# A decoder layer on eight cores: the low parts of context and projection weights move from GpSimd to VectorE

**Profiler page.** The page is one execution under the profiler, slowest core; times in us unless marked ns, Lnnn a source line. Parts: engine busy times, 40 slices in busy tenths (PEclk is TensorE's granted clock), DMA queues, the critical chain, the costliest instruction groups (busy, mean ns, idle before and its releaser), DMA issues.

```text
span 115.4 us, 3132 instructions; the slowest of 8 cores (109.9 to 115.4 us)
## 1 busy us (share of the span) xinstructions
PE 101.9 (88%) x1349; PEld 75.8 (66%) x1349; DVE 54.6 (47%) x140; ACT 70.5 (61%) x118; POOL 25.8 (22%) x27
## 2 busy tenths in 40 slices
PE   6675999999999999999999999999999666997910
PEld 2142989958986889878877777777777435344810
DVE  4006288908840415003222444458695592773851
ACT  4012177832667357669949998899999994004700
POOL 8914808990001710700000000000000000160010
PEclk9999999999999999999999999999999985599999
DMA  1999999999840000000000000000000000000001
GB/s 47 158 286 312 255 325 305 207 213 321 310 180 3 0 6 0 0 3 6 0 0 6 0 6 6 0 6 0 6 6 0 6 0 0 0 0 0 6 0 40
DMA packets 3419, 8.71 MB, mean 75 GB/s; under 512 B 478, under 2 KB 1486, under 8 KB 3150
## 3 DMA queue, kind: packets, MB, share of 16 engines
q1 hardware_dynamic: 3336, 8.46, 26.3%
q10 hardware_dynamic: 70, 0.06, 0.1%
HBM read 8.40 MB, written 0.11 MB: 74 GB/s over the span
## 4 chain that ended last, share of the span: by engine, by line
PE 61%; issue 12%; ACT 7%; DVE 7%; DMA 6%; POOL 2%; SPq 1%; POOLq 1%; DVEq 0%
PE SC L589 14%; PE W L560 10%; PE W L563 9%; PE A L563 9%; DMA craw<-in_ctx_in 6%; PE A L608 6%; PE A L560 5%; ACT P L766 5%; POOL small L884 2%; PE A L623 2%; ACT down_raw L757 2%; PE SC L483 1%; ACT up_raw L757 1%; DVE chi L893 1%; PE SC L517 1%
## 5 line engine op out<-in xcount | busy, mean ns | idle before, releaser
L766 ACT ACTIVATE P<-SC,mbias,mscale 125x896 f32<-125x896 f32 x24 | 26.2, 1096 | 1.7 <-PE SC L589 1.3
L1056 DVE TENSOR_SCALAR P<-P 125x896 f32<-125x896 f32 x24 | 15.0, 627 | 25.4 <-ACT P L766 25.2
L589 PE MATMUL SC<-qbd,kst 64*125 64x224 f32 x192 | 24.3, 373 | 0.1
L589 PEld LDWEIGHTS SC<-qbd,kst 64*125 64x125 f32 x192 | 16.3, 183 | 2.6 <-issue 0.7
L861 POOL TENSOR_TENSOR clo<-craw,chi 128x1000 fp32r<-128x1000 f32 x5 | 11.7, 2346 | 19.0 <-ACT chi L741 17.1
L608 PEld LDWEIGHTS A<-P,v 125*32 125x32 f32 x768 | 10.9, 109 | 7.6 <-issue 5.6
L608 PE MATMUL A<-P,v 125*32 125x56 f32 x768 | 14.4, 216 | 1.1 <-DVE P L1056 1.1
L884 POOL TENSOR_TENSOR small<-small,neg_half 128x1 f32<-128x1 f32 x4 | 2.2, 555 | 59.1 <-DVE small L1095 50.1
L629 PE MATMUL SC<-warm_w 128*128 128x512 bf16 x34 | 11.3, 498 | 1.1 <-DVE warm_w L940 1.1
L724 ACT ACTIVATE kst<-W,kc 128x500 f32<-128x500 f32 x8 | 5.4, 680 | 6.2 <-PE W L560 6.0
L727 ACT COPY v<-W 125x256 f32<-125x256 f32 x12 | 4.5, 376 | 7.0 <-PE W L563 6.8
(11 more groups left out here) (183 smaller groups left out, 174.5 us busy)
## 6 DMA issues: line engine op xcount, KB each, us to landing
craw<-in_ctx_in SPq DMA_DIRECT2D x6, 500.0 KB, 7.5
up_raw<-in_w_up SPq DMA_DIRECT2D x1, 1024.0 KB, 13.5
down_raw<-in_w_down SPq DMA_DIRECT2D x1, 1024.0 KB, 16.1
rl<-in_rows_late SPq DMA_DIRECT2D x1, 640.0 KB, 10.7
wo<-in_w_o SPq DMA_DIRECT2D x2, 256.0 KB, 6.9
w<-in_w_first SPq DMA_DIRECT2D x1, 384.0 KB, 5.3
re<-in_rows_early SPq DMA_DIRECT2D x1, 320.0 KB, 9.4
wv_raw<-in_w_v SPq DMA_DIRECT2D x1, 256.0 KB, 6.4
```

Of the source, the lines that this page charges most:

```text
L589: mm = te.matmul(SC[0:CT, t % 2, h, QUAD * r:QUAD * r + QUAD], kst[b][rows_h, r, CT * i:CT * i + CT], qbd[b][rows_h, r, :, :], start=r == ...
L766: se.activation(P[t % PR][:, :].rearrange("p (a n) -> p a n", a=2), SC[0:CT, t % 2, :, 0:HQ], ACT.Exp, bias=mbias[:, t:t + 1], scale=mscal ...
L1056: ve.tensor_scalar(P[t % PR][:, :], P[t % PR][:, :], EXP_MAX, EXP_MIN, ALU.min, ALU.max).then_inc(p2_clip, 1)
```

**Old kernel.**

- time, median of 3: 117.03 us (116.97 to 117.13)
- profiled execution: 117.21 us, span 115.4 us on the slowest core
- TensorE matmul busy: 101.9 us (88%)
- VectorE busy: 54.6 us (47%)
- ScalarE busy: 70.5 us (61%)
- GpSimd busy: 25.8 us (22%)
- low parts of chunks on GpSimd (L861): 5, 11.7 us, 2346 ns each

**Computes.**

```python
k = _nan_clean(proj(at, Wk, bk, T))      # at: context, (16, 1500, 256)
v = _nan_clean(proj(at, Wv, bv, T))      # proj: y = x @ W.T + b
scores = jnp.einsum('bhsd,bhtd->bhst', q, k) / scale
...
probs = jax.nn.softmax(scores, axis=-1)
ctx = jnp.einsum('bhst,bhtd->bhsd', probs, v)
```

**Patch.** The low parts are no longer made on GpSimd. VectorE makes them with the same instruction, at set points of its queue; the semaphores stay.

```diff
         @block.gpsimd
-            def split_weights(i):
-                ...
-            def split_low(n):
-                ...
-            split_weights(0)
-            split_low(1)
-            split_weights(1)
-            split_low(2)
             ge.wait_ge(negm_ready, 1)
             ge.tensor_tensor(drop[:, :, :], spread(negm[:, :], 1, NH), spread(dh, 2, SEQ), ALU.mult)\
               .then_inc(drop_ready, 1)
-            split_low(3)
             ge.wait_ge(x_in, 16)
             ge.tensor_tensor(xb[:, :], xt[:, :], re[:, R_BO1:R_BO1 + D], ALU.add).then_inc(xb_ready, 1)
-            split_low(4)
             ...
-            split_low(5)
         @block.vector
+            def split_low(n):
+
+                ve.wait_ge(chi_ready, n + 1)
+                if n >= CS:
+                    ve.wait_ge(piece_ready, chunk_end(n - CS))
+                ve.tensor_tensor(clo[:, n % CS, :, :], craw[:, n % CR, :, :], chi[:, n % CS, :, :].bitcast(F32),
+                                 ALU.subtract).then_inc(clo_ready, 1)
+
+            def weights_low(i):
+
+                hi, lo, r = ((wv[0], wv[1], wv_raw), (wk[0], wk[1], wk_raw))[i]
+                ve.wait_ge(whi_ready, i + 1)
+                ve.tensor_tensor(lo[:, :, :].rearrange("p k n -> p (k n)"), r,
+                                 hi[:, :, :].rearrange("p k n -> p (k n)").bitcast(F32), ALU.subtract)\
+                  .then_inc(wlo_ready, 1)
             ...
+            weights_low(0)
             split(0)
             ...
+            split_low(1)
             ve.wait_ge(re_in, 16)
             ...
             route(0)
+            weights_low(1)
             ve.wait_ge(set_zero, 3)
             for part in range(1, 6):
                 route(part)
             ...
                                  spread(spread(dj, 2, HD), 1, NKV), ALU.mult).then_inc(vbd_ready, 1)
 
+            split_low(2)
             for j in range(2):
                 ve.wait_ge(s1_ready, j + 1)
             ...
+            split_low(3)
             ve.wait_ge(mask_in, 16)
             ...
             ve.tensor_copy(pT[:, 4:8, :].rearrange("p g n -> p (g n)"), S[1]).then_inc(pTb_copied, 1)
 
+            split_low(4)
             ve.wait_ge(o1_ready, 1)
             ...
             queries(0)
             queries(1)
+            split_low(5)
```

**Outcome.** Change in run time: +4.6%.

The kernel after takes 122.55 us (median of 4, 121.57 to 123.09) against 117.08 us (116.97 to 117.32) before: ratio 1.0455, 95% interval 1.0368 to 1.0543. It is 5.5 us slower. The eight spans are now 117.4 to 120.9 us; before they lay between 109.9 and 115.4. The profile before is of core 7, the one after of core 0, the slowest of each.

A forecast was written before the change was run, and what follows sets the result against it. The prediction took a nearly unbroken chain of TensorE pieces to bound the kernel up to about 78 us. It summed 117.03 + 1.1 (chunk 2) + 2.1 (chunk 3) + 0.15 (start) to near 120.4 us, range 119.3 to 121.8.

The forecast's parts named there:

- TensorE's wait is paid in full: Up to about 78 us the chain is nearly unbroken TensorE pieces, so any wait there counts in full.
- The rival: The 3 us shift is taken up in the ScalarE-paced stretch after 78 us, VectorE is freed: 117.0 us; faster 0.05.
- What a low part costs on VectorE: One chunk's low part takes 1.20 us on VectorE, about half of GpSimd's 2.35 us.
- the gain from freeing it of GpSimd: VectorE's negm step of 1.14 us, seemingly waiting on GpSimd's chunk 2, should fall by about 0.9 us.
- The second wait: TensorE waits another 2.1 us for chunk 3's low part, there at 31.2 us behind the last score subtraction, wanted at 29.1.
- The first wait: TensorE waits 1.1 us at chunk 2's first piece: third product due at 22.8 us, low part ready at 23.9.
- What the waits cost behind them: Behind the waits for chunks 2 and 3, later work only moves by the waits; no further cost is added.
- the sum: Whole kernel: 117.03 + 1.1 (chunk 2) + 2.1 (chunk 3) + 0.15 (start), near 120.4 us.

**Why the forecast had the direction and not the size.**

The forecast was 120.4 us (119.3 to 121.8) and the measured time 122.55, so the loss was 5.5 us where 3.3 was forecast. The main cause is that the low parts of context chunks 2 and 3 stand too late in VectorE's queue: TensorE waits for them twice, 2.74 and 2.12 us on the slowest core, and there its clock falls to its lower level, 1.2 of 2.4 GHz, behind both waits. With all the same work on VectorE and only these two instructions put earlier, the kernel took 116.55 us.

- **That TensorE's wait is paid in full because it bounds the kernel up to 78 us**: right. The lateness of 5.1 us at the end of the self-attention's softmax is still 5.5 us at the end of the span. The rival, that the later stretch paced by ScalarE takes up the shift, did not happen.
- **What a low part costs on VectorE, and the gain from freeing it of GpSimd**: right. It took 1.19 us (1.20 forecast), and the negm step fell from 1.14 to 0.18 us, as forecast.
- **The second wait, 2.1 us**: right, 2.12 on the slowest core. It is fixed by the order: VectorE takes chunk 3 only behind the score subtraction, which itself waits for TensorE. With chunk 2 taken back to GpSimd it was still 1.9 to 2.1 us on every core.
- **The first wait, 1.1 us**: the size was off, and so was the reading. The moment at which TensorE needs chunk 2 was taken from one core, the slowest, which came to it at 22.66 us. On the fastest core before, TensorE came to it at 19.51 us while VectorE ended the vbd writes at 21.2. After the change VectorE has chunk 2 at 22.4 us on core 0, where TensorE was ready at 19.6. VectorE comes there by its own chain of loads, rope and routing, and so the wait differs from core to core: 2.3 to 2.7 us on four, 1.4 to 1.7 on the others. Taking chunk 2 back to GpSimd was worth 2.4 us.
- **What the waits cost behind them**: this is the step that failed. The forecast moved the pieces by the waits and kept the durations of the rows before, 0.71 us for six matmuls; for the clock it had no term, and no reason for leaving it out. But behind the waits the pairs took 0.63 us in place of 0.40, at a granted clock of 0.57 from 22 to 26 us. Against cores of the same execution whose clock stayed up, this cost core 0 about 1.3 and 1.5 us. That is 2.8 us against the 2.2 by which the sum fell short; the rest came back at chunk 2, where TensorE of the slowest core went on no later than before (22.46 against 22.66 us) in place of the 1.1 us later of the forecast. These two errors cancelled up to the second wait, which is luck: the forecast had TensorE go on with chunk 3 at 31.2 us, and core 0 did so at 31.34. With nine matmuls of ones set into each wait, whose result nothing uses and which bring the low parts no sooner, the clock was 1.00 from 24 to 38 us on all eight cores and the kernel took 120.59 us, 2.0 us less by the ratios to before. With chunk 3 alone put ahead of the score subtraction, a wait of 2.1 us less was worth 4.1 us.

Two things stay open. One is the split of the first wait's 2.4 us between standing still and the clock; on the slowest core the clock's part was about 1.3. The other is why the clock fell behind the same second wait of 2.1 us on six cores and stayed up on two, which took 1.5 us less from there to the softmax's transposes.

**What to carry to other kernels.**

A new wait of TensorE is to be priced at the wait and, as a second term that may or may not come, at a stretch at half clock behind it: here a wait of 2.1 us cost 2.5 where the clock stayed up and 1.5 more where it fell, and taking it away was worth 4.1. When work moves to an engine with a strict order, what counts is not its share of busy time but what stands ahead of it in the queue and whether that itself waits for the consumer; an instruction that is needed early goes ahead of such a wait, where the engine idles anyway. Read the moment at which the consumer comes from all the cores, and not from the slowest alone: here it lay between 19.2 and 22.7 us.

**What the runs showed of the hardware.**

GpSimd's subtractions held VectorE up by whole microseconds before the change, on some cores more than the profile of core 7 showed. The timeline of VectorE on core 0 of the kernel before:

```profile
15.73 1.54 DVE L962 TENSOR_TENSOR qkr<-qkr,rcos 128x384 f32<-128x384 f32 x1
17.20 2.36 DVE L912 TENSOR_SCALAR er<-er 64x64 f32<-64x64 f32 x1
```

and that of GpSimd on the same core:

```profile
15.43 1.42 POOL L851 TENSOR_TENSOR wk_lo<-wk_raw,wk_hi 128x512 fp32r<-128x512 f32 x1 [0.87 <-ACT wk_hi L715]
17.16 2.35 POOL L861 TENSOR_TENSOR clo<-craw,chi 128x1000 fp32r<-128x1000 f32 x1 [0.30 <-ACT chi L741]
```

After the change the same two steps of VectorE took 0.56 and 0.18 us. The 64x64 step ends at 19.56, just behind GpSimd's 19.51: it looks held until GpSimd's instruction is over, and not merely slower beside it. The Trainium skill, "GPSIMD Engine Reference", section "Specifications", says that GpSimd's SBUF interfaces are shared with VectorE, with contention against VectorE instructions that have two SBUF inputs or run in a two-port mode. The trace agrees for the step with two SBUF inputs (L962), 1.54 against 0.56 us. The 64x64 step has one input and was held too, 2.36 against 0.18; whether it ran in a two-port mode no run here shows. The lateness reached TensorE: before the change it stood still for 1.42, 1.84 and 2.26 us ahead of the self-attention's scores on cores 0, 3 and 4, and went on within 0.1 us of the end of kbd. The clock stayed at 1.00 behind these three.

After the change the clock fell to its lower level behind waits, 0.57 from 22 to 26 us after TensorE of core 0 had stood still for 2.74 us, but not behind every one: the same second wait of 2.1 us was followed by a fall on six cores and by 1.00 on cores 4 and 5. The Trainium skill, "TensorE: Matmul & The Clock Gate", part 1, has the lower level as the state of an idle engine. The trace agrees in so far as every fall to that level between 20 and 36 us came behind a wait; which waits bring one no run here shows. With the low parts of chunks 2 and 3 back on GpSimd, two cores had 0.81 and 0.82 from 20 to 26 us while TensorE was busy for 6.00 of 6.00 us, and two cores each read 0.81 for some microseconds with chunk 2 alone back and with the waits filled. A pair took 0.43 us there, against 0.40 at full clock and 0.63 at the lower level, so this is neither of the two levels, and no run here shows its reason.
